# Moving the head-pair products of the second attention out of the tail of the first, in an eight-core transformer kernel

## The edit

Parts one and two of the head pairs go from the last steps of X0 to the router F0a: part one ahead of the key norms, while the norm is under way, part two ahead of the transpose of thread 0 and, for thread 1, behind its logits. Part three goes behind the first products of experts 0 and 1 and uses the two `t` banks. The keys and values of part one lie in `numerators` in place of `big`, which F0 writes. ACT rounds the weights of experts 0 and 1 in one place behind the last evictions of X0, and the first weights of expert 2 one step earlier, ahead of the second copies of part three; POOL's part follows. The list of SyncE is unchanged.

```diff
--- before.py
+++ after.py
@@ -297,8 +297,8 @@
         big = sb("big", [P, THREADS, 2 * H8 * HALF])
         vp = big[:, :, TILES * 512:]
         values_F = [big[:, s, 0:T * H8 * D].rearrange("p (k h d) -> p k h d", k=T, h=H8) for s in range(THREADS)]
-        kvT = big[:, :, 0:2 * GROUP * KEYS].rearrange("p s (j k) -> p s j k", j=2)
         ee = sb("numerators", [P, THREADS, 4 * SEQ])
+        kvT = ee[:, :, 0:2 * GROUP * KEYS].rearrange("p s (j k) -> p s j k", j=2)
 
         out_A = ring[:, 0:2, :].rearrange("p n c -> p (n c)").rearrange("p (h i d) -> p h i d", h=H8, i=T)
         xs = sb("x_res", [P, THREADS, T, D])
@@ -452,6 +452,10 @@
             js = slice(0, 2) if UNIT_HEADS[st] == 8 else slice(u % 2, u % 2 + 1)
             return sc[:, s, js, 0:4 * KEYS].rearrange("p j (h k) -> p j h k", h=4)
 
+        def pair_banks(st, s, part):
+
+            return ((0, "t"), (1, "t")) if st == "X1" and part == 2 else ((s, "a"), (s, "b"))
+
         def turned_tile(s, tile):
 
             return big[:, s, tile * CHUNKS * P:(tile + 1) * CHUNKS * P].rearrange("p (c q) -> p c q", c=CHUNKS)
@@ -571,25 +575,25 @@
 
                     wq, wk_, wv, wo = h1 if st == "X1" else h3
                     chunks = range(g * GROUP, (g + 1) * GROUP)
-                    for odd, b in enumerate("ab"):
+                    for odd, (p, b) in enumerate(pair_banks(st, s, part)):
                         r = slice(odd * DH, (odd + 1) * DH)
-                        claim(s, b, st, g, part)
+                        claim(p, b, st, g, part)
                         if part == 0:
                             pe.wait_ge(heads1_in if st == "X1" else heads3F_in, 16)
-                            if b == "a":
-                                keep_busy(s, b, f"pairs {st} {g}")
-                        elif b == "a":
+                            if odd == 0:
+                                keep_busy(p, b, f"pairs {st} {g}")
+                        elif odd == 0:
                             pe.wait_ge(*after("read", s, "b", st, g, 0))
                         for i, c in enumerate(chunks):
                             keys = slice(i * KEYS, (i + 1) * KEYS)
                             if part == 0:
-                                ins = nc.tensor.matmul(bank(s, b)[:, keys], (wk_, wv)[odd][:, c * P:(c + 1) * P],
+                                ins = nc.tensor.matmul(bank(p, b)[:, keys], (wk_, wv)[odd][:, c * P:(c + 1) * P],
                                                        small_("ctxT"), start=True, stop=True)
                             elif part == 1:
-                                ins = nc.tensor.matmul(bank(s, b)[:, keys], wq[r, c * P:(c + 1) * P],
+                                ins = nc.tensor.matmul(bank(p, b)[:, keys], wq[r, c * P:(c + 1) * P],
                                                        kvT[r, s, 0, keys], start=True, stop=True)
                             else:
-                                ins = nc.tensor.matmul(bank(s, b)[0:KEYS, i * D:(i + 1) * D], kvT[r, s, 1, keys],
+                                ins = nc.tensor.matmul(bank(p, b)[0:KEYS, i * D:(i + 1) * D], kvT[r, s, 1, keys],
                                                        wo[r, c * P:(c + 1) * P], start=True, stop=True)
                         ins.then_inc(*t.tick("pairs", st, g, part, odd))
                     if part == 2:
@@ -735,13 +739,9 @@
                             values(k - 3)
                         if k >= 2 and len(chunks_of(st, k - 2)) == 2:
                             turn_probs(k - 2, 1)
-                        if st == "X0" and k >= units:
-                            head_pairs("X1", s, s, k - units)
                         yield
                     values(units - 1)
                     yield
-                    if st == "X0":
-                        head_pairs("X1", s, s, 2)
                     yield
 
                 def key_norms():
@@ -765,9 +765,12 @@
                 def router(st, s):
 
                     if st == "F0a":
+                        head_pairs("X1", s, s, 0)
                         if s == 0:
                             key_norms()
                         yield
+                        if s == 0:
+                            head_pairs("X1", s, s, 1)
                         turned(st, s)
                         yield
                     else:
@@ -792,6 +795,8 @@
                     ins.then_inc(*t.tick("logits", s, st))
                     yield
                     if st == "F0a":
+                        if s == 1:
+                            head_pairs("X1", s, s, 1)
                         yield from idle(steps_of(st) - 3)
                         return
                     if s == 1:
@@ -854,8 +859,11 @@
                     if s == 0:
                         for p in range(THREADS):
                             hidden(p, 0)
+                        head_pairs("X1", 0, 0, 2)
                         for p in range(THREADS):
                             gates_turned(p)
+                    else:
+                        head_pairs("X1", 1, 1, 2)
                     hidden(s, 1)
                     yield
                     for i in range(F0_EACH + 1):
@@ -1180,9 +1188,9 @@
                         read(s, b, st, "V")
 
                 def head_pairs(st, s, g, part):
-                    for odd, b in enumerate("ab"):
+                    for odd, (p, b) in enumerate(pair_banks(st, s, part)):
                         act.wait_ge(*after("pairs", st, g, part, odd))
-                        keys = bank(s, b)[:, 0:GROUP * KEYS]
+                        keys = bank(p, b)[:, 0:GROUP * KEYS]
                         if part == 0:
                             ins = nc.scalar.activation(kvT[:, s, odd, :], keys, ACT.Copy)
                         elif part == 1:
@@ -1194,10 +1202,10 @@
                             own = slice(g * 2 * GROUP * D, (g + 1) * 2 * GROUP * D)
                             dst = V[0:KEYS, own].rearrange("p (c o d) -> p c o d", c=GROUP, o=2)
                             ins = nc.scalar.activation(dst[:, :, odd, :],
-                                                       bank(s, b)[0:KEYS, :].rearrange("p (c d) -> p c d", c=GROUP),
+                                                       bank(p, b)[0:KEYS, :].rearrange("p (c d) -> p c d", c=GROUP),
                                                        ACT.Copy)
                         ins.then_inc(*a.tick(("pair parts", "keys ready", "values ready")[part], st, g))
-                        read(s, b, st, g, part)
+                        read(p, b, st, g, part)
 
                 def head_products(s):
                     for k, b in enumerate("abty"):
@@ -1231,6 +1239,8 @@
                         .then_inc(*a.tick(f"w{part + 1} high", n))
 
                 def norm(st, s):
+                    if st == "F0a":
+                        head_pairs("X1", s, s, 0)
                     yield from idle(NORM_STEPS[st])
                     if st == "F0a":
                         turned(st, s)
@@ -1239,6 +1249,9 @@
                         for k in range(T):
                             nc.scalar.activation(tmp[:, s, k * D:(k + 1) * D], xn[:, s, k, :], ACT.Square,
                                                  accum_out=sq[:, s, k:k + 1]).then_inc(*a.tick("norms", s))
+                        if s == 1:
+                            for p in range(THREADS):
+                                head_pairs("X1", p, p, 1)
                         yield
                         return
                     yield
@@ -1297,15 +1310,12 @@
                             act.wait_ge(*after("shifted", s, st, k))
                             e = unit(st, s, k)
                             nc.scalar.activation(e, e, ACT.Exp, scale=SCALE[st]).then_inc(*a.tick("exps", s, st, k))
-                        if st == "X0" and k >= units:
-                            head_pairs("X1", s, s, k - units)
-                        if st == "X0" and s == 0 and k >= units:
-                            rounded(0, k - units)
-                        yield
-                    yield
-                    if st == "X0":
-                        head_pairs("X1", s, s, 2)
-                        rounded(1, s)
+                        yield
+                    if st == "X0" and s == 0:
+                        for part in range(2):
+                            for n in range(THREADS):
+                                rounded(part, n)
+                    yield
                     yield
 
                 def router(st, s):
@@ -1354,13 +1364,16 @@
                                 .then_inc(*a.tick("hidden high", e))
 
                     if s == 0:
-                        for p in range(THREADS):
-                            hidden(p, 0)
+                        hidden(0, 0)
+                        head_pairs("X1", 0, 0, 2)
+                        hidden(1, 0)
                         for p in range(THREADS):
                             gates_turned(p)
```

(6 more changed lines are left out.)

## The computation

```python
x = x + L0_xattn(layernorm(x), ctx, ctx)      # X0: 16 heads, softmax over 77 keys
x = x + L0_ffn(layernorm(x))                  # F0: router (F0a), 16 experts, 4 chosen, all computed
x = x + L1_xattn(layernorm(x), ctx)           # X1: 16 heads of 64
...
# X1, folded per head h (it does not depend on x):
#   k = ctx @ w_k, v = ctx @ w_v              (part one: keys and values of the head pairs)
#   keys_h = w_q[h] @ k[h].T                  (part two)
#   values_h = v[h] @ w_out[h]                (part three)
# and then scores = xn @ keys_h, out = probs @ values_h
```

## The kernel as it stood

| | |
|---|---|
| time, median of three runs | 453.18 us (450.76 to 468.74) |
| the profiled execution's own time | 452.98 us |
| its span on the slowest core | 451.2 us (cores 439.4 to 451.2) |
| busy PE / DVE / ACT / POOL | 82% / 71% / 45% / 38% of the span |
| granted TensorE clock, 60 to 67 us / 67 to 93 us | 0.97 / 0.77 |
| TensorE busy, 34 to 52 us | 17.96 of 18 us |
| TensorE busy, 60 to 67 us | 3.53 of 7 us |
| chain that ended last, by engine | PE 58%, DVE 27%, ACT 6%, POOL 3%, DMA 2% |

### Profiler output for the unedited kernel

The page is one execution under the profiler, slowest core; times in us unless marked ns, Lnnn a source line. Parts: engine busy times, 40 slices in busy tenths (PEclk is TensorE's granted clock), DMA queues, the critical chain, the costliest instruction groups (busy, mean ns, idle before and its releaser), DMA issues.

```text
span 451.2 us, 6216 instructions; the slowest of 8 cores (439.4 to 451.2 us)
## 1 busy us (share of the span) xinstructions
PE 371.1 (82%) x1894; PEld 283.1 (63%) x1894; DVE 321.4 (71%) x1255; ACT 201.2 (45%) x467; POOL 172.8 (38%) x185
## 2 busy tenths in 40 slices
PE   6879969999999996897799994675544988788595
PEld 3669847777777763596276993554423767557455
DVE  6791474668768965963796854999999869746652
ACT  2445575556656731341444343215222578257022
POOL 4153121656756841441030400377666835000120
PEclk9999997888888887888699998558566999999888
DMA  8800134444445537000012100020000000000000
GB/s 205 294 2 2 32 93 130 114 117 120 119 101 132 107 125 232 1 1 0 1 48 84 57 1 1 0 58 1 1 0 1 3 1 2 0 1 0 2 0 12
DMA packets 11063, 24.85 MB, mean 55 GB/s; under 512 B 894, under 2 KB 5398, under 8 KB 10775
## 3 DMA queue, kind: packets, MB, share of 16 engines
q1 hardware_dynamic: 11011, 24.45, 19.7%
q10 hardware_dynamic: 20, 0.01, 0.0%
HBM read 23.35 MB, written 1.11 MB: 54 GB/s over the span
## 4 chain that ended last, share of the span: by engine, by line
PE 58%; DVE 27%; ACT 6%; POOL 3%; issue 3%; DMA 2%; SPq 0%; DVEq 0%; POOLq 0%
PE scores L832 9%; PE turned L851 8%; DVE selection L1650 8%; PE result L706 5%; DVE m8b L1643 4%; PE scores L879 4%; PE turned L846 3%; PE scores L659 3%; PE result L921 3%; PE turned L679 3%; PE scores L1022 2%; DVE probabilities L1666 2%; DVE mx L1664 2%; DVE xn L1581 2%; DVE sums L1675 1%
## 5 line engine op out<-in xcount | busy, mean ns | idle before, releaser
L2194 POOL TENSOR_TENSOR w_low<-expert_ring,w_high 128x512 fp32r<-128x512 f32 (+1 forms) x32 | 40.9, 1296 | 55.9 <-ACT w_high L1230 51.7
L1344 ACT ACTIVATE big<-scores,small_weights 128x512 f32<-128x512 f32 x64 | 41.9, 681 | 25.6 <-PE scores L832 24.0
L2119 POOL TENSOR_TENSOR rstd<-ve,minus_half 128x2 f32<-128x2 f32 (+1 forms) x16 | 10.9, 682 | 100.5 <-DVE ve L1574 100.5
L1650 DVE MATCH_REPLACE8 selection<-m8b,selection 128x77 f32<-128x77 f32 x192 | 40.2, 222 | 0.0
L706 PE MATMUL result<-values_X_X,big 128*128 128x128 f32 x260 | 38.9, 306 | 0.7 <-ACT big L1262 0.7
L706 PEld LDWEIGHTS result<-values_X_X,big 128*128 128x128 f32 x260 | 37.2, 221 | 2.4 <-ACT big L1262 1.5
L679 PE MATMUL turned<-ident,probabilities 128*128 128x128 f32 (+2 forms) x130 | 23.9, 310 | 17.6 <-POOL probabilities L2161 8.3
L659 PE MATMUL scores<-keys_X_X,queries 128*128 128x308 f32 x64 | 25.4, 531 | 15.6 <-ACT probabilities L1275 14.4
L2179 POOL TENSOR_TENSOR probabilities<-probabilities,rs 128x616 f32<-128x616 f32 (+1 forms) x20 | 22.2, 1113 | 40.1 <-DVE rs L1679 40.1
L832 PE MATMUL scores<-x_high,w_high 128*128 128x512 f32 x64 | 35.0, 546 | 2.9 <-POOL w_low L2194 2.9
L1262 ACT ACTIVATE big<-turned 128x384 f32<-128x384 f32 (+2 forms) x40 | 20.3, 512 | 35.1 <-PE turned L679 35.1
(11 more groups left out here) (272 smaller groups left out, 956.7 us busy)
## 6 DMA issues: line engine op xcount, KB each, us to landing
expert_ring<-in_experts SPq DMA_DIRECT2D x24, 512.0 KB, 5.0
productsF<-gates_by_row SPq DMA_DIRECT2D x16, 256.0 KB, 5.0
head_weights<-in_heads SPq DMA_DIRECT2D x1, 2048.0 KB, 14.0
head_weights<-in_heads3F SPq DMA_DIRECT2D x1, 2048.0 KB, 11.0
small_weights<-in_small SPq DMA_DIRECT2D x1, 832.0 KB, 8.0
values_by_rows<-values_X_X SPq DMA_DIRECT2D x1, 616.0 KB
values_X_X<-values_by_rows SPq DMA_DIRECT2D x1, 576.0 KB
values_by_rows<-values_X_X SPq DMA_DIRECT2D x1, 308.0 KB
```

The lines of the kernel that those rows point to most:

```text
L1344: nc.scalar.activation(big[:, s, (slot_ + f) * SEQ:(slot_ + f + 1) * SEQ], sc[:, s, f % 2, :], ACT.Gelu, bias=bias1(e, f)).then_inc(*a.tic ...
L1650: nc.vector.match_replace(work, m8[:, s, h, :], src, TAKEN).then_inc(*v.tick())
L2194: nc.gpsimd.tensor_tensor(low[:, n % 2, cols], raw(n, part)[:, cols], exact(high[:, n % 2, cols]), ALU.subtract)\
```

## A guess before measuring

The prediction took TensorE's order of work to bound the first attention's end, and TensorE the steady expert run. 4.2 us gained, less 2 for ScalarE copies and 0.5 for SyncE's queue, gave about 1.7 us off: 451.4 us, range 447.5 to 455.0.

## Measured

Change in run time: +1.1%.

The changed kernel takes 456.44 us (median of four runs, 455.43 to 457.67); the kernel before took 452.03 us beside it. The ratio is 1.0107, with a 95% interval of 1.0072 to 1.0142: about 1% slower. Some executions run with one die at a lower clock; the ratios leave these out, so they need not equal the quotient of two medians.

What follows compares the result with a forecast made beforehand.

Steps and rivals of the forecast that it cites:

- The tail of the first attention gets some 6 us shorter.: First attention's end: without two groups each of parts one and two ahead, the last value products end some 6 us sooner.
- The normed tokens are transposed about 4.2 us sooner, since three of the four moved groups of small products fill the time in which TensorE waits for the norm.: Norm after the first attention: three moved groups, 5 us, go into TensorE's wait; transposes come about 4.2 us sooner, not 6.
- Copies on ScalarE give back about 2 us, so the steady run of experts starts about 2 us sooner.: Before expert 2: copies of parts two and three join ScalarE's chain to POOL's weights, costing 2 us; steady run about 2 us sooner.
- From there the run is bounded by TensorE, and the late queue costs perhaps 0.5 us.: Steady expert run: TensorE bounds it; SyncE's later round trip puts expert 4's load at about 74 us, costing perhaps 0.5 us.
- The strongest way to slower: First experts: late gate rows and loads stall VectorE, then TensorE, 3 us or so over the gain; about 456 us.

## Review

### Why the prediction was wrong

The forecast was 451.4 us, a gain of about 1.7 us; the changed kernel took 456.44 us against 452.03 us, a ratio of 1.0107 [1.0072, 1.0142]. The main cause is the in-order queue of SyncE: the folded values now come about 10 us later, their round trip through DRAM (issued at 63.98 us in place of 53.77) stands ahead of the gate rows and of expert 4's load, and TensorE stood idle for 8.05 us at expert 4's first products, 7.90 to 9.31 us on the eight cores. Expert 4's load stood in the queue for 6.8 us after its buffer was free, and then took 6.80 us itself (6.1 to 7.5 on the eight cores, 3.4 to 4.3 before). With only the round trip moved behind the experts' loads the changed kernel took 445.56 us, 0.9942 [0.9904, 0.998] of the kernel before; on another chip 446.64 us against 453.64 us of the changed kernel itself.

- *The tail of the first attention gets some 6 us shorter.* Right: the last value products ended at 43.08 us in place of 49.85, 6.8 us sooner.
- *The normed tokens are transposed about 4.2 us sooner, since three of the four moved groups of small products fill the time in which TensorE waits for the norm.* Right: 49.63 us in place of 54.23, 4.6 us.
- *Copies on ScalarE give back about 2 us, so the steady run of experts starts about 2 us sooner.* Right: expert 2's first products began at 64.38 us in place of 66.99, 2.6 us.
- *From there the run is bounded by TensorE, and the late queue costs perhaps 0.5 us.* This step failed, and it decided the sign. The place was named: the trip started at 63.98 us (64.5 forecast), and its write was complete 4.75 us later (4.7). Three sizes behind it were wrong. The write of the gates, behind the read-back of the values, was complete 3.23 us after its issue ended (70.71 to 73.94), where it took 1.10 us before (63.76 to 64.86), so expert 4's load left at 75.74 us and not at 74. The load itself took 6.80 us, against 4.0 us before on the slowest core. And TensorE was ready much sooner than I allowed: I read its pace from the slowest core of the kernel before, whose granted clock was 0.75 from 64 to 76 us, while the changed kernel ran there at 0.95. On core 5 of the kernel before, at a granted clock of 1.00, expert 0's last product ended at 71.59 us and not at 73.58 as on the slowest core; less the 2.6 us gained, that gives 69.0. In the changed kernel it ended at 68.95 us, not near 71.5, and expert 4 was wanted at 76.5 us. Load, rounding on ScalarE and the low part on POOL ended at 84.54 us.
- *What follows a stall.* I counted none of it. After the 8 us the granted clock was 0.50, the 1.2 GHz level, and fifteen matmuls took 6.07 us in place of the 3.71 us of the fifteen like them at expert 2: 2.36 us more. The Trainium skill, "TensorE: Matmul & The Clock Gate", section "HAM oscillation — how this bites in real kernels", says that idle gaps of TensorE bring the slow clock back; the granted clock of 0.50 in this trace agrees.
- *The strongest way to slower* named the mechanism, gate rows and expert loads held back by the late queue until VectorE and then TensorE wait for them, at about 456 us. VectorE did wait for a gate row, once on each core for 4.0 to 7.4 us, but the chain that ended last runs through expert 4's load and not through VectorE. That the figure came so near owes something to luck: the same kernel measured again took 453.64 us. Having priced the queue at half a microsecond, I left 456 us outside the range (447.5 to 455.0).

That a late round trip by itself costs time was seen with the kernel before, nothing moved, and its round trip made to wait until the gates were ready: 1.011 [1.0003, 1.0217] of its time, an interval that only just excludes no change, with stalls of 2.45 to 6.03 us at the same place. The hold in the queue and the slower load came together wherever the late trip stood ahead of expert 4's load, so what each costs alone is not shown; with the gates' write and four gate rows put ahead of the trip, the load was still held and the changed kernel took 451.42 us. That the moved work is not to blame was seen with the round trip late: the moved work stayed, and the kernel was faster than before. Nor was that gain the clear queue's own, for the kernel before with the round trip late took 449.29 us, a ratio of 1.0002 [0.9965, 1.004]. A lower granted clock over the whole run (0.87 against 0.90) came with the first runs of the changed kernel only; in a second session it was 0.89 to 0.90, the ratio 1.0042 [0.997, 1.0115] beside a kernel before that spread from 447.94 to 474.79 us, and the stall 6.61 to 9.70 us. So part of the measured 1% may be that session's clock; this stays open.

The Trainium skill, "DMA: Bandwidth & Descriptors", section "Anatomy of one DMA — SWDGE (gpsimd) path", says that a semaphore wait of a DMA is held by the sequencer that issues it, before dispatch. SyncE's queue in this trace behaves so: nothing behind the wait at 63.98 to 68.73 us was issued, though the gates were ready at 60.6 us.

### What to carry to other kernels

When work is moved later, follow its output into every in-order queue that it passes, and ask what stands behind it there: here a result that nobody needed for another 100 us blocked the load that the next stage needed at once. Order such a queue by first need, and put slow round trips where their wait holds back nothing. And read the pace at which a stage will ask for its data from an undisturbed core, not from the slowest one, whose low clock hides how short the slack is.

### What the runs showed of the hardware that was not expected

A small write can be slow because of its neighbours: the gates (two writes of 16 KB) were complete 1.10 us after their issue in the kernel before, and 3.23 us after it in the changed kernel, where a read-back of 576 KB had been issued just ahead; it was 2.8 us in the kernel before with its round trip held, and 1.1 us again in the changed kernel with the trip put late. The Trainium skill, "DMA: Bandwidth & Descriptors", section "Queues, rings and completion order", says that the semaphore increment of a DMA lands only after every earlier write of the same DMA engine; the 3.23 us agree with that, though no run here tells it from a plain sharing of the DMA engines.

The write of 616 KB of folded values took 4.75 us to its completion with quiet queues, and 9.04 us on the slowest core behind four gate rows of 256 KB each. Expert 4's load of 512 KB took 3.4 to 4.3 us on the eight cores of the kernel before and 3.5 to 4.8 us with the round trip out of the way, but 6.1 to 7.5 us in the changed kernel, and up to 9.1 us with rows and values issued ahead of it.
